# An attention block with 48-row score products for two heads side by side, and the after-attention pieces ahead of the value products

**Profile.** How to read it: one execution, slowest core, us unless ns; L and a number is a source line. 1 busy time by engine, 2 the same in 40 slices (tenths; PEclk the granted TensorE clock), 3 DMA queues, 4 the chain that set the end, 5 groups by cost and what they waited for, 6 DMA issues and landing times. The chain is left out here.

```text
span 803.5 us, 14123 instructions
## 1 busy us (share of the span) xinstructions
PE 740.7 (92%) x5201; PEld 555.1 (69%) x5201; DVE 432.4 (54%) x780; ACT 562.0 (70%) x873; POOL 126.5 (16%) x164
## 2 busy tenths in 40 slices
PE   3799819999999999999998995999999999999997
PEld 2688704334444444344437995999999999999997
DVE  2987750001322232232446773787777786776767
ACT  1476518998788878888874442878778778778753
POOL 5511160000010310211030140011111101101100
PEclk9899968999999999999999997999999999999999
DMA  8289928276463918291210048467577576676345
GB/s 247 110 236 251 299 91 184 34 85 71 48 79 40 150 22 108 37 145 34 72 43 19 1 143 221 135 239 244 202 246 236 197 257 214 214 264 209 133 151 185
DMA packets 79911, 118.44 MB, mean 147 GB/s; under 512 B 10564, under 2 KB 58264, under 8 KB 79832
## 3 DMA queue, kind: packets, MB, share of 16 engines
q1 hardware_dynamic: 70064, 100.68, 48.2%
q0 software_dynamic: 4640, 13.92, 6.3%
q10 hardware_dynamic: 5128, 2.84, 1.4%
HBM read 86.67 MB, written 30.73 MB: 146 GB/s over the span
## 5 line engine op out<-in xcount | busy, mean ns | idle before, releaser
L856 ACT ACTIVATE prob<-sc 128x1024 f32<-128x1024 f32 x256 | 248.0, 1022 | 62.3 <-PE sc L1530 62.2
L1439 PE MATMUL sc<-xt_p,w_p 128*128 128x256 f32 x1392 | 181.1, 286 | 3.3 <-issue 1.8
L881 ACT ACTIVATE h_f<-sc,b_sb 128x256 f32<-128x256 f32 x232 | 99.3, 491 | 116.4 <-issue 98.1
L1439 PEld LDWEIGHTS sc<-xt_p,w_p 128*128 128x128 f32 x1392 | 170.5, 191 | 7.2 <-issue 6.4
L1530 PE MATMUL sc<-q_stack,k_stack 112*128 112x512 f32 x512 | 152.4, 420 | 7.0 <-issue 6.5
L1530 PEld LDWEIGHTS sc<-q_stack,k_stack 112*128 112x128 f32 x512 | 87.4, 190 | 82.8 <-ACT prob L856 53.7
L1557 PE MATMUL pv<-prob,v 128*17 128x512 f32 x1024 | 134.7, 598 | 0.3 <-ACT prob L856 0.3
L1327 DVE TENSOR_TENSOR h_p<-h_f,h_p 128x512 fp32r<-128x512 f32 x116 | 79.9, 690 | 68.2 <-ACT h_p L884 68.0
L884 ACT ACTIVATE h_p<-sc,b_sb 128x256 fp32r<-128x256 f32 x232 | 100.2, 503 | 0.0
L1668 PE MATMUL pv<-w_p,h_p 128*128 128x256 f32 x720 | 88.7, 283 | 0.0
L1668 PEld LDWEIGHTS pv<-w_p,h_p 128*128 128x128 f32 x720 | 87.4, 191 | 0.0
(11 more groups left out here) (240 smaller groups left out, 663.2 us busy)
## 6 DMA issues: line engine op xcount, KB each, us to landing
w_raw<-in_L_ffn_ew SPq DMA_DIRECT2D x42, 1024.0 KB, 7.2
k_stack<-k_rows SPq DMA_DIRECT2D x48, 256.0 KB, 9.6
k_rows<-stage_p SPq DMA_DIRECT2D x32, 256.0 KB, 5.7
q_stack<-q_rows SPq DMA_DIRECT2D x48, 128.0 KB, 10.3
x_in<-slot_x SPq DMA_DIRECT2D x21, 257.0 KB, 6.2
q_rows<-stage_p SPq DMA_DIRECT2D x16, 256.0 KB, 3.5
y_tok<-q_stack POOLq DMA_DIRECT2D x4, 1024.0 KB, 14.9
w_raw<-in_L_ffn_sw SPq DMA_DIRECT2D x4, 1024.0 KB, 7.8
```

The source lines that it names most:

```text
L856: nc.scalar.activation(prob[w % 2][u % 2][:, :, :], sc[u % 3][:, :, :], ACT.Exp, scale=SCALE).then_inc(exp_done, 1)
L881: last = nc.scalar.activation(h_f[f % 2][:, m % 2, :], hps(f)[:, m % 2, :], ACT.Relu, bias=b1_sb[s % 3][:, m:m + 1])
L1439: last = mm(dst, lhs(a, k), rhs(b, k), start=(i == 0), stop=(i == len(todo) - 1))
```

**Old kernel.**

| what | us |
|---|---|
| three runs | 804.24, 809.33, 813.02 (median 809.33) |
| the profiled execution, its own time | 805.26 |
| its span from first to last instruction | 803.5 |
| attention: first exponential to last | 122.64 to 417.6 |
| a batch of attention: the first, each later one | 67.43, 75.51 |

**Computes.**

```python
q = (layernorm(x) @ Wq + bq).reshape(4, 512, 16, 16)       # per head 16 columns
k = (ctx @ Wk + bk).reshape(4, 1024, 16, 16)
v = (ctx @ Wv + bv).reshape(4, 1024, 16, 16)
attn = softmax(clip(einsum('bhqd,bhkd->bhqk', q, k) * 16 ** -0.5, -1e4, 1e4))
x = x + tanh(g_xattn) * (einsum('bhqk,bhkd->bqhd', attn, v) @ Wo + bo)
n = rmsnorm(layernorm(x)) * norm_weight
out = x + tanh(g_ffn) * (shared_mlp(n) + sum over the 2 best of 8 experts of weight * expert_mlp(n))
```

**Change tried.** The score matmul contracts 48 rows, those of its head alone: head 0 in rows 0 to 47, head 1 in rows 64 to 111. Both heads' queries lie in one version of `q_stack`; the second one is kept as a source of zeros for a transfer that clears `y_tok`. So the zeros in the stacks are no longer needed: three of the four fills on GpSimd are gone, and SyncE's wait for them. In the built program the two score matmuls of a unit are placed on 64 rows of the array each, from row 0 and from row 64; before, both were placed on all 128 rows. The piece for the batch before, and one transpose group at the end (`turn_x(0)`), stand ahead of the step's value products.

```diff
-    ROWS = 64 + len(PASSES) * DH
+    ROWS = len(PASSES) * DH
...
-                        for rows, stack, part in ((k_rows, k_stack, parts[0]), (q_rows, q_stack[:, :, a], parts[1]))]
+                        for rows, stack, part in ((k_rows, k_stack, parts[0]), (q_rows, q_stack[:, :, 0], parts[1]))]
...
-                    sp.wait_ge(zeros_set, 1)
...
-            step(nc.gpsimd.memset(k_stack[32:64, :, :].bitcast(F32), 0.0))
-            step(nc.gpsimd.memset(q_stack[0:64, :, 1, :].bitcast(F32), 0.0))
             norm_x(0)
-            step(nc.gpsimd.memset(q_stack[32:64, :, 0, :].bitcast(F32), 0.0))
-            nc.gpsimd.memset(q_stack[64:P, :, 0, :].bitcast(F32), 0.0).then_inc(zeros_set, 1)
+            nc.gpsimd.memset(q_stack[64:P, :, 1, :].bitcast(F32), 0.0).then_inc(zeros_set, 1)
...
-                               q_stack[64:P, :, 0, :].bitcast(F32)).then_inc(zeros_out, 16)
+                               q_stack[64:P, :, 1, :].bitcast(F32)).then_inc(zeros_out, 16)
...
-                return mm(dst[:, a, :], k_stack[0:ROWS, 2 * g + i, kt * P:(kt + 1) * P],
-                          q_stack[0:ROWS, 2 * g + i, a, :], start=True, stop=True)
+                rows = slice(64 * a, 64 * a + ROWS)
+                return mm(dst[:, a, :], k_stack[rows, 2 * g + i, kt * P:(kt + 1) * P],
+                          q_stack[rows, 2 * g + i, 0, :], start=True, stop=True)
...
-                        values(w)
                         if (i := post_slot(b, s)) is not None:
                             post(b - 1, i)
                         if w == B * WS - 2:
                             turn_x(0)
+                        values(w)
```

**Outcome.** The kernel now needs 3.7% less time.

| what | before | after |
|---|---|---|
| runs timed together, median (lowest to highest) | 807.36 (804.24 to 813.02) | 778.79 (774.14 to 782.07) |
| profiled execution, its own time (span) | 805.26 (803.5) | 774.14 (772.4) |
| batches of attention, first to last | 67.43, 75.51, 75.51, 76.48 | 59.92, 67.49, 67.48, 71.08 |
| span's start to the first exponential | 122.64 | 121.87 |
| behind the last exponential | 385.95 | 384.56 |

The ratio of the times is 0.9634, 95% interval 0.9556 to 0.9712. The two profiled executions differ by 31.1 us: 28.96 in attention, 0.77 ahead of it and 1.39 behind it. The forecast for attention was 29.7 (8.2 + 23.4 - 1.9).

A forecast was written before the change was run, and what follows sets the result against it. The prediction took the matrix engine to set attention's pace while ScalarE waits. First batch -8.2, later batches -23.4, roundings +1.9, projections -4.0: together -33.7, 771.6 us from the profiled execution, 775.6 from the median; it said 773, range 757 to 791.

The forecast's parts named there:

- The forecast for attention: Attention: first batch 8.2 us less, three later batches 23.4 less together, ScalarE's weight roundings 1.9 more.
- The scores: Attention's score matmuls: two halves share the array fully; scores 0.66 us a step, and a step without a piece 1.84.
- The estimate of 0.30 for a pair: Score matmuls, by the skill's page: a pair takes some 0.30 us, not 0.23; round 1.79, time about 7 us higher.
- The pieces and the order: Later batches of attention: 17 steps with a piece stay matrix bound; a batch takes 67.7 us in place of 75.51.
- The wait in step 8: Later batches: the matrix engine waits 1.0 us for VectorE's read of the piece before, once in each.
- The new changeover: Steps with a piece: the piece between scores and values adds one changeover, 0 to 0.20 us, taken as 0.15.
- The roundings: Last batch: ScalarE rounds two weight tiles, 2 x 1.91 us; between 0 and 3.8 us lost, taken as 1.9.
- the clock among the rivals: Attention: the matrix engine idles 0.2 us a step, the clock falls to 1.2 GHz, about 950 us; chance 0.02.
- The projections: Ahead of attention: with one fill gone, normalization takes 4.6 us, not 7.94; saving taken as 4.0, bounds 0 and 5.4.
- The saving by the clock: Projections: if the shorter wait of some 2 us leaves the matrix engine at 2.4 GHz, 2.1 us more are saved.
- The sum: Whole kernel: -8.2, -23.4, +1.9 and -4.0 make -33.7 us; from the profiled 805.26 this gives 771.6.
- The signs of being wrong: Changed profile: score matmuls 0.2 us or more apart, granted clock in attention below 1.00, or projections ending where they did.

**Why the prediction was right, and the term that failed.**

- **The scores: right, and shown.** Two halves share the array fully. A unit's two matmuls start together; the scores took 0.67 to the next piece (198.82 to 199.49), the step 1.83 where 1.84 was forecast, the first batch 59.92 for 59.2 (its first 6 us ran at a clock of 0.50). On one half the same matmuls took 1.12. The estimate of 0.30 for a pair, which the prediction worked out from the four row tiles of the Trainium skill's "TensorE: Matmul & The Clock Gate", section "Measured speedup vs the span model", is not borne out for two halves: the 0.33 per unit, load or changeover included, left no room for it.
- **The pieces and the order: right in size, one cause wrong.** A later batch took 67.49, forecast 67.7. The wait in step 8 was 0.94 on the engine and 1.0 in the step, where 1.0 was forecast. The new changeover was some 0.2 in the common step, the upper bound: a step with two transposes takes 2.01 where round and piece, the 2.26 of before less 2.11, make 1.65 + 0.15 = 1.80. The prediction put it down to the piece's new place; it is due to the half-array scores in either order, since full-array scores with the new order have none (1.04 us to the piece) and half-array scores with the old order keep the 2.01. Undone alone, the order gave back its wait of 1.0, less 0.4 in two other steps.
- **The roundings: size nearly right, mechanism wrong.** Forecast +1.9. The roundings themselves cost less: at 1.00 a last batch takes 69.4, 1.95 more than the one before it, and before the change it was 0.97 more, so 1.0. But behind the second one the matrix engine waits 1.23 and 0.51 us, and then the clock fell to 1.2 GHz for 3.4 us. That cost 1.7 us in the profiled execution, so 2.6 in all, and the longer fall of 13.7 us cost 5.8 in three other kernels with the same code there. The prediction put the clock among the rivals, as all or nothing, and not here.
- **The projections: the term that failed.** "I take -4.0, as the transfers too can start earlier." The first part happened as worked out: one normalizing instruction held, 4.67 us for 4.6, a wait of 1.14 for some 2. The first query transposes started 5.6 us earlier; 2.3 of this is an earlier start of this execution's first keys (14.89 against 17.18). Counted from the first keys they start after 14.0 us in all eleven profiles without the fills and after 17.3 in the three with them: the 3.3 that was forecast. The saving by the clock was luck: it was 1.00 behind this wait here (28.80 to 33.00) and in two of the other ten, and 0.50 for 3.4 or 6.9 us in eight. But 0.5 of the lead was left at the last product and 0.8 at the first exponential. The transfers bound the stage from 42 to 98 us: taking 2.3 MB out of it brought the last product 5.4 us forward (3.0 to 5.4 in the five kernels that do so), and putting the fills back moved it by 0.6, within the scatter of 100.7 to 104.9 in six kernels with the same projections. The row was in the prediction ("might give part of it back"), with its share of 1.02; the weight given to it was wrong.
- **The median.** The sum gave 771.6 for the profiled execution, which took 774.14: 3.2 more that the projections did not give, 0.7 more in attention, and 1.4 less behind it, which stood in no term and hid part of the miss by luck. The median lies 4.7 above that execution, the fastest of four. The other three had a mean granted clock of 0.958 to 0.962, the profiled one 0.973; three profiled kernels with the longer fall in the last batch have 0.958 to 0.964. So the clock was lower in them; that it was so in the last batch is likely and not shown, since only one execution was profiled.
- **The signs of being wrong.** Of the three that the prediction named, two came true: the projections ended where they did (101.98 for 102.51), and the granted clock in attention was below 1.00 (0.98 in the last batch, 0.50 for 3.4 us of it; 0.95 in the first, where it had been 0.98). They point at the two terms above. The third, scores 0.2 us or more apart, is the one on which the gain rests, and it did not come true. The range has a slip: its low end counts from 771.6 and its high end from 773, to which 786 adds the median's 4.1 once more; from 771.6 the high end is 780, and 784 from the median.

**What to carry to other kernels.**

Here a stage that the transfers bound swallowed the lead that the engines got inside it; ask what ends last at the end of the stage, not at the place of the edit. Here halves of the array paid only when both were fed at once: half the rows one after the other cost the same time, and half the clock. When an engine stops being the bound, look at the granted clock where it now waits, and look for small instructions held by a neighbour: in this kernel such a hold ahead of attention was worth 8 us, more than the order's wait (3) and the fall of the clock (2 to 6).

**What the runs showed of the hardware.**

- With all score matmuls on the same 48 rows, the matrix engine was busy for 20.00 of 20 us and was granted 0.50, through the whole first batch and on into the second (to 253.0); it rose to 1.00 in stretches with pieces. With 112 rows, or with both halves at once, the batches ran at 0.91 to 1.00.
- Behind the flag the engines take a branch, and its code comes by transfers, five packets here. When what was left of 2.3 MB of loads stood in front (1.26 MB from the flag to 121), they came over 11 us behind the flag and the first scores 14.7 us after it, in place of 5.4 to 5.9.
- GpSimd's additions of 2.3 us each stretched VectorE's 16 x 4 instructions from 0.15 to 2.2 us, one after the other, and cost 8 us ahead of attention, before and after: the way from the last query products to the flag takes 13.15 us in both, 4.9 without them.
